# A two-layer perceiver on one core: the first cross attention's end merged with the convolution, and the later stages' beginnings by token tile

## The chip, the core and the metric

The kernel runs on one core of a Trainium2 chip. A core has four engines that compute and that wait for each other through semaphores only: TensorE (PE, matrix products into PSUM), VectorE (DVE), ScalarE (ACT) and GpSimd (POOL, which does not reach PSUM). SyncE (SP) issues the transfers. The metric is the time of one execution on the device in microseconds, lower is better.

## The reference

512 tokens of width 512 pass through two layers over a context of 8192 rows. Each line below is one stage of the kernel, all of it in float32:

```python
x = x + L0_xattn(layernorm(x), ctx)   # 16 heads, 8192 keys:  softmax(q k^T / sqrt(32)) v, then @ W_o.T
x = x + L0_attn(layernorm(x))         # dynamic convolution, taps 3, 7, 11, 21 by pairs of heads
x = x + L0_ffn(layernorm(x))          # ternary weights, conv of 3, silu
x = x + L1_xattn(layernorm(x), ctx)   # 16 heads, causal: only the first 512 keys are ever seen
x = x + L1_attn(layernorm(x))         # 16 heads, 512 keys
x = x + L1_ffn(layernorm(x))          # silu(gate) * up, down
```

The convolution, with its weights mixed from a learned kernel (`dyn`) and a fixed one (`base`):

```python
c = x_h @ Wc[h]
dyn = einsum("bnr,rk,rd->bnkd", c, A[h, :, :k], V[h])
alpha = sigmoid(alphas[h])
K_hat = alpha * dyn + (1 - alpha) * base[h, :k]
o_h = einsum("bnkd,bnkd->bnd", K_hat, windows(x_h, k))
...
out = concat @ W_out.T + b_out
```

## The kernel before

Every engine has a program of its own, written in the order in which its parts appear in the code; there is no scheduler. Waits are on counts of semaphores. P is 128, KT is 4 (tiles of 128 tokens or of 128 channels), HPG is 4 (heads in a group of 128 channels).

A product in which exactness matters is a split one (`split_product`, line 41): both sides are cut into a high part in the format fp32r (ACT, a copy) and the low rest (DVE or POOL, a subtraction), and three fast products stand for one. A plain float32 product is one call in the program and two records in the trace.

The stages, in order:

- `context_maxima` (to about 570 us): queries, keys and values, and the maximum of each row of scores.
- `context_mixing` (about 570 to 1112 us): 64 units, four groups of heads times 16 chunks of 512 keys. In a unit PE makes 16 tiles of scores (L671), ACT takes the exponential of each (L608, 512 columns), DVE adds the tiles up for the softmax's denominator (L637 and L640, 2048 columns each, seven in two units), and PE multiplies them with the values (L692). Every second unit PE sums DVE's totals over the partitions into one PSUM bank (`add_up`, L677). At a group's end DVE copies the mixed values out of PSUM into `O` (L644), and after the last one the denominators of all groups into `L` (L646). SP loads keys and values four units ahead (`load(n)`).
- End of the block: all engines meet, semaphores are cleared, and a second block begins.
- `finish_cross`: W_o and x are loaded, DVE inverts `L` (L778), PE spreads it over the channels of each head (L798, four calls), DVE scales `O` (L783), ACT and DVE cut it (L766, L786), ACT and POOL cut W_o (L763, L773), PE multiplies in a split product (48 calls at L41), DVE adds to x (L790). On DVE the gates of the convolution (`convolution_gates`, L1018 to L1030: the sigmoids, the scaled V and the scaled base) stand between the cuts and that addition.
- `dynamic_convolution`: PE forms the outer products of Wc and V (L1218, 16 calls), which ACT copies (L1096) before it takes the root of the layer norm (L1098). DVE ends the norm (`normalise`, L110 to L122), PE turns the tokens (L1223), and 48 split calls project them. Then the result is turned back (L1236), the sum of w1's magnitudes is formed (L856; DVE makes a mean of it, L861, after four of its first taps), the tokens are flipped (L1247), the bias of the output is put in place (L1251, four calls) and a ring of 16 steps runs: PE a banded product (L1278) and a product with the outer products (L1284), ACT a copy, DVE a product and an addition (L1193, L1196) and one or two taps (L1168).
- `ternary_ffn`, then, in a third block, two `attention_layer` (causal cross, tag `xc`; self, tag `sa`) and `gated_ffn` (`gu`, `gd`). Each begins alike: DVE normalises, ACT takes a root, PE turns 16 tiles of 128 x 128, ACT and DVE cut the result, and the first projection (48 calls at L41) starts when its weights are cut as well.

## Time and profile before

| what | us |
|---|---|
| median of 3 runs | 1688.36 (1687.66 to 1688.73) |
| the profiled execution | 1686.92, of which 1685.1 lie between its first and last instruction (the span) |
| PE busy | 1550.7 (92%) |
| DVE busy | 1308.0 (78%) |
| ACT busy | 1148.5 (68%) |
| POOL busy | 266.5 (16%) |
| mean granted clock of TensorE | 0.952 of full |

All times below count from the span's start. A busy share says little by itself: in `context_mixing` three engines are busy nearly all the time, and between the stages one waits for the other. There the order of the engines' rows in time tells what ends last.

### The profile page before, as it was taken

The page shows a single profiled execution, that of the slowest core. Times are in us where ns is not written, and L with a number is a line of the kernel's source. Part 1 is how long each engine was busy: PE and PEld are TensorE (multiplying, and loading weights), DVE is VectorE, ACT ScalarE, POOL GpSimd, SP SyncE. Part 2 cuts the span into 40 slices and gives each one's busy share as a digit, 9 for nine tenths or more (in the row PEclk, how much of TensorE's full clock was granted, in tenths as well). Part 3 has the DMA queues.
Part 4 walks back from the last instruction along what each step waited for, and adds up shares of the span by engine and source line. Part 5 has one row for each costly group of instructions (what it writes and reads, how often), then busy time and mean ns, then how long its engine had stood idle before and what let it go on. Part 6 is the DMA issues. An engine that isn't in the chain of part 4 may idle for free. (4 is left out here: it accounts for less than half of the span.)

```text
span 1685.1 us, 23894 instructions
## 1 busy us (share of the span) xinstructions
PE 1550.7 (92%) x8246; PEld 903.2 (54%) x8248; DVE 1308.0 (78%) x3127; ACT 1148.5 (68%) x2157; POOL 266.5 (16%) x280
## 2 busy tenths in 40 slices
PE   7999999999999999999999999978966677888798
PEld 5666666666666544444444444436554444644676
DVE  4777777777877699999999999976878675596542
ACT  4666666666666699999999999945676243574431
POOL 6224223323424300000000000031000310410000
PEclk9999999999999999999999999987987769979999
DMA  7442433424335775555555555345000821530420
GB/s 216 159 150 103 147 122 129 150 101 151 115 136 173 192 156 125 126 126 126 125 125 126 125 129 126 77 149 211 1 2 0 194 70 32 136 98 1 133 92 25
DMA packets 107838, 197.26 MB, mean 117 GB/s; under 512 B 9285, under 2 KB 15461, under 8 KB 107206
## 3 DMA queue, kind: packets, MB, share of 16 engines
q1 hardware_dynamic: 107718, 195.73, 40.8%
q8 instruction: 66, 1.08, 0.3%
q14 instruction: 54, 0.44, 0.1%
HBM read 128.36 MB, written 54.56 MB: 109 GB/s over the span
## 5 line engine op out<-in xcount | busy, mean ns | idle before, releaser
L608 ACT ACTIVATE mix_probs<-l0x_bank 128x512 f32<-128x512 f32 x1024 | 508.6, 628 | 24.5 <-PE l0x_bank L671 24.5
L415 DVE CUSTOM_DVE_ANT_0 cm_above<-l0x_bank,cm_above 128x256 f32<-128x256 f32 x1024 | 372.8, 420 | 115.0 <-ACT cm_above L351 115.0
L640 DVE TENSOR_TENSOR mix_psums<-mix_psums,mix_probs 128x2048 f32<-128x2048 f32 x192 | 440.1, 2292 | 20.7 <-ACT mix_probs L608 0.9
L351 ACT ACTIVATE cm_above<-l0x_bank 128x512 f32<-128x512 f32 x512 | 279.4, 600 | 113.6 <-PE l0x_bank L460 113.5
L671 PE MATMUL l0x_bank<-l0x_qs,mix_ks 98*128 98x512 f32 x1024 | 280.0, 414 | 0.0
L671 PEld LDWEIGHTS l0x_bank<-l0x_qs,mix_ks 98*128 98x128 f32 x1024 | 182.4, 188 | 163.9 <-ACT mix_probs L608 82.5
L692 PE MATMUL l0x_bank<-mix_probs,mix_v 128*32 128x512 f32 x2048 | 245.3, 597 | 0.0
L41 PE MATMUL l0x_bank<-cm_ctx,cm_wk 128*128 128x512 f32 x816 | 223.9, 411 | 0.8 <-POOL cm_ctx L274 0.8
L41 PE MATMUL l0x_bank<-cm_wv,cm_ctx 128*128 128x512 f32 x816 | 223.7, 410 | 0.0
L41 PEld LDWEIGHTS l0x_bank<-cm_ctx,cm_wk 128*128 128x128 f32 x816 | 143.1, 188 | 57.5 <-issue 32.4
L41 PEld LDWEIGHTS l0x_bank<-cm_wv,cm_ctx 128*128 128x128 f32 x816 | 143.3, 188 | 55.7 <-issue 31.2
L460 PE MATMUL l0x_bank<-cm_k_cut,cm_q_hi 32*128 32x512 f32 x1024 | 133.3, 494 | 0.3 <-DVE l0x_mxc L415 0.3
L692 PEld LDWEIGHTS l0x_bank<-mix_probs,mix_v 128*32 128x32 f32 x2048 | 56.7, 109 | 119.0 <-issue 105.1
L460 PEld LDWEIGHTS l0x_bank<-cm_k_cut,cm_q_hi 32*128 32x128 f32 x1024 | 52.7, 181 | 93.3 <-issue 86.9
L392 POOL CAST cm_ctx<-cm_ctx_raw 128x512 fp32r<-128x512 f32 x64 | 39.1, 611 | 327.1 <-DMA cm_ctx_raw<-ctxT 326.9
L941 POOL MEMSET dw_padded<- 32x275 f32 x1 | 0.3, 317 | 547.8 <-POOLq L94 547.8
L415 DVE DVE_READ_ACCUMULATOR2_ANT l0x_mxc<- 128x1 f32 x1024 | 84.9, 83 | 0.0
L394 POOL TENSOR_TENSOR cm_ctx<-cm_ctx_raw,cm_ctx 128x512 fp32r<-128x512 f32 x64 | 82.5, 1290 | 5.1
L637 DVE TENSOR_TENSOR mix_psums<-mix_probs 128x2048 f32<-128x2048 f32 x32 | 73.1, 2285 | 10.4 <-ACT mix_probs L608 10.4
L379 ACT COPY cm_v<-l0x_bank 128x512 f32<-128x512 f32 x68 | 39.9, 586 | 42.2 <-PE l0x_bank L41 42.2
L363 ACT CAST cm_k_cut<-l0x_bank 128x512 fp32r<-128x512 f32 x64 | 37.5, 586 | 39.4 <-PE l0x_bank L41 39.4
L430 DVE TENSOR_TENSOR cm_k_cut<-l0x_bank,cm_k_cut 128x512 fp32r<-128x512 f32 x64 | 43.9, 686 | 9.1 <-ACT cm_k_cut L363 9.1
(350 smaller groups left out, 1744.1 us busy)
## 6 DMA issues: line engine op xcount, KB each, us to landing
mix_ks<-ctx_keys SPq DMA_DIRECT2D x192, 256.0 KB, 4.2
ctx_keys<-cm_k_cut SPq DMA_DIRECT2D x34, 1024.0 KB, 4.3
cm_ctx_raw<-ctxT SPq DMA_DIRECT2D x34, 512.0 KB, 6.6
ctx_values<-cm_v SPq DMA_DIRECT2D x17, 1024.0 KB, 5.2
mix_v<-ctx_values SPq DMA_DIRECT2D x64, 256.0 KB, 2.6
w_raw<-L_ffn_w SPq DMA_DIRECT2D x8, 1024.0 KB, 9.8
at_ks<-ctx_keys SPq DMA_DIRECT2D x12, 256.0 KB
gu_raw<-L_ffn_w_gate SPq DMA_DIRECT2D x3, 1024.0 KB, 5.3
```

The costliest lines, as they stand in the source:

```text
L41: ins = pe.matmul(out, w(k), x(k), start=start and n == 0, stop=stop and n == 3 * steps - 1)
L351: nc.scalar.activation(above[n % MX_SLOTS][:], bank[:, b:b + 2, HALF:], ACT.Relu).then_inc(max_cut, 1)
L379: nc.scalar.copy(v[c % 2][:, :, t, :], bank[:, 6 + t % 2, :].rearrange("p (g d) -> p g d", g=KT)).then_inc(v_n, 1)
L394: nc.gpsimd.tensor_tensor(b[1][:, k, :], raw_k, f32(b[0][:, k, :]), ALU.subtract).then_inc(cut_lo, 1)
L415: nc.vector.tensor_tensor_reduce(out=rest, in0=bank[:, b + j, 0:HALF], in1=rest, scale=1.0, scalar=-FAR, op0=ALU.add, op1=ALU.max, accum_o ...
L430: nc.vector.tensor_tensor(k_cut[c % 2][1][:, m, :], bank[:, 6 + m % 2, :], f32(k_cut[c % 2][0][:, m, 0:CHUNK]), ALU.subtract).then_inc(k_l ...
L460: ins = nc.tensor.matmul(bank[:, b + j % 2, :], q_hi[part, g, P * t:P * t + P], k_cut[c % 2][0][part, g, HALF:], start=True, stop=True)
L608: nc.scalar.activation(probs[n % NPROBS][:, j, t, :], bank[:, i % RING, :], ACT.Exp, scale=SCALE).then_inc(ring_read, 1)
L637: nc.vector.tensor_tensor(total[:], p[:, :, 0, :], p[:, :, 1, :], ALU.add).then_inc(tile_added, 2)
L640: nc.vector.tensor_tensor(total[:], total[:], p[:, :, t, :], ALU.add).then_inc(tile_added, 1)
L671: nc.tensor.matmul(bank[:, i % RING, :], ks[n % NKV][0:KROWS, j, t * P:(t + 1) * P], qs[0:KROWS, n // CHUNKS, j, :], start=True, stop=True ...
L692: ins = nc.tensor.matmul(bank[DH * j:DH * j + DH, pv, :], v[n % NKV][:, t, DH * j:DH * j + DH], probs[n % NPROBS][:, j, t, :], start=(c == ...
```

## The change

**The end of the first cross attention.** The denominators of the first three groups no longer wait for the end. After the second unit of the last group DVE copies them to `L`; SP stores them, reads them back folded into 128 rows of 48, DVE inverts these, SP stores them and loads them spread over the channels in twelve transfers, and after units 55, 56 and 57 DVE scales three quarters of `O`. W_o and x are loaded during the mixing. The last group's mixed values are copied by ACT. The product with W_o is now a plain float32 one (16 calls) instead of a split one (48), and its first calls stand ahead of the last `add_up`. The two blocks are one. Cut W_in on DVE instead of POOL, load it during the mixing, take the exponentials of the gates right after the mixing's last one.

**The convolution.** The gates move behind the cut of the turned tokens on DVE, the outer products behind the projection on PE (their copies on ACT behind w1's magnitudes), and the four products that place the output's bias into steps 1 to 4 of the ring.

**The beginnings.** In `ternary_ffn` ACT takes the root ahead of the first cut of w2. In `xc`, `sa` and `gu` PE turns a tile of tokens as soon as it is normalised. In `xc` and `sa` two fills (L1681) move behind the tokens' cut; in `xc` DVE takes two of POOL's four subtractions on the first weight. In `sa` the first weight is loaded and cut before the layer ahead is done. `xc` and `sa` end with a root of one column (`root_table`), so that the next stage's table is in place. At the very start x comes in two transfers instead of four.

```diff
@@ context_mixing, SP
             for n in range(NKV, UNITS):
                 if n == CHUNKS:
                     after(sp, Q.second_keys + Q.second_values_stored)
+                    sp.dma_start(wo[:], rows(I["L0_xattn_W_o"])).then_inc(wo_in, 16)
+                    sp.dma_start(keep["x"][:], rows(I["x"])).then_inc(wo_in, 16)
+
+                if n == after_first + 6:
+                    sp.wait_ge(sums_read, 1)
+                    for j in range(HPG):
+                        sp.dma_start(sums_out[:, j, :], keep["L"][DH * j:DH * j + FIRST_GROUPS, :]).then_inc(sums_stored, 16)
+                if n == after_first + 7:
+                    sp.wait_ge(sums_stored, 16 * HPG)
+                    sp.dma_start(folded[:], sums_out.rearrange("g j t -> (g j t)").rearrange("(p f) -> p f", f=FOLD)).then_inc(folded_in, 16)
+                if n == after_first + 9:
+                    sp.wait_ge(folded_n, 1)
...
+                if n == after_first + 10:
+                    sp.wait_ge(sums_stored, 16 * HPG + 16)
+                    sp.wait_ge(rows_in, 16 * 2)
+                    for g in range(FIRST_GROUPS):
+                        for j in range(HPG):
+                            sp.dma_start(spread_sums[DH * j:DH * j + DH, g, :], inverse_out[g, j:j + 1, :].to_broadcast([DH, TOK])).then_inc(spread_in, 16)
                 load(n)
@@ finish_cross
-            outward_product(nc, pe, at, w, at_lo, w_lo, [ps_o[:, t, :] for t in range(KT)], projected)
...
+        def outward(g, tiles):
+            for t in tiles:
+                ins = nc.tensor.matmul(bank[:, t, :], O[:, g, P * t:P * t + P], Q.wo[:, g, :], start=(g == 0), stop=(g == last))
+                if g == last:
+                    ins.then_inc(projected, 1)
...
+        outward(0, range(KT))
+        Q.add_up(UNITS // SPAN - 1)
+        outward(1, range(KT))
+        outward(2, range(KT // 2))
+        pe.wait_ge(inverted, 1)
+        nc.tensor.matmul(bank[:, spread_bank, :], spread[:, last, :], L[:], start=True, stop=True).then_inc(spreaded, 1)
+        outward(2, range(KT // 2, KT))
+        pe.wait_ge(Q.scaled, last + 1)
+        outward(last, range(KT))
@@ finish_cross, DVE
+        after(dve, Q.sums_read + Q.sums_stored)
+        nc.vector.reciprocal(L[:], bank[:, Q.sums, :]).then_inc(inverted, 1)
+        for k in range(KT):
+            dve.wait_ge(c.w_hi, k + 1)
+            nc.vector.tensor_tensor(c.w[0][1][:, k, :], c.raw[:, k, :], f32(c.w[0][0][:, k, :]), ALU.subtract).then_inc(c.w_lo, 1)
+        dve.wait_ge(spreaded, 1)
+        dve.wait_ge(last_out, 1)
+        nc.vector.tensor_tensor(O[:, last, :], bank[:, spread_bank, :], O[:, last, :], ALU.mult).then_inc(Q.scaled, 1)
@@ attention_layer
+            weight = (lambda i: w[i % 2]) if cfg.cross else (lambda i: w[(i + 1) % 2])
+            BY_POOL = KT // 2 if cfg.cross else KT
...
-                after(sp, done)
+                after(sp, done if cfg.cross else room_free)
...
+                if not cfg.cross:
+                    after(act, probs_free)
+                    weights(0)
+                after(act, done)
                 root()
...
-                    pe.wait_ge(normed_n, NORM_ALL)
-                    for k in range(KT):
-                        for t in range(KT):
-                            ins = nc.tensor.transpose(bank[:, TURNED + k, P * t:P * t + P], normed[:, t, P * k:P * k + P], ident[:])
+                    for t in range(KT):
+                        pe.wait_ge(normed_n, NORM_ALL - KT + t + 1)
+                        for k in range(KT):
+                            ins = nc.tensor.transpose(turns(t)[:, k, :], normed[:, t, P * k:P * k + P], ident[:])
                         ins.then_inc(turned, 1)
```

**How the order moves.** TensorE, from the last values of the mixing to the projection of the convolution (`l0x_bank` is the mixing's PSUM, `l0o` the old product, `dc` the convolution). Before:

```order
L692 MATMUL l0x_bank<-mix_probs,mix_v 32x512 x16
L677 MATMUL l0x_bank<-mix_psums,mix_ones_at 32x512 x4
L2208 UNCONDITIONAL_BRANCH
L793 UNCONDITIONAL_BRANCH
L798 MATMUL l0o_ps_r<-top_L,top_spread 128x512 x4
L41 MATMUL l0o_ps_o<-l0o_w,l0o_at 128x512 x48
L1211 UNCONDITIONAL_BRANCH
L1218 MATMUL dc_ps_b<-dw_vs,dw_wc 128x128 x16
L1223 MATMUL dc_ps_a<-top_ident,dc_normed 128x128 x16
L41 MATMUL dc_ps_b<-dc_xt,dw_w 128x512 x48
```

The same place on TensorE in the change:

```order
L743 MATMUL l0x_bank<-mix_probs,mix_v 32x512 x16
L829 UNCONDITIONAL_BRANCH
L833 MATMUL l0x_bank<-mix_wo,top_O 128x512 x4
L728 MATMUL l0x_bank<-mix_psums,top_ones 32x512 x4
L833 MATMUL l0x_bank<-mix_wo,top_O 128x512 x6
L846 MATMUL l0x_bank<-top_L,top_spread 128x512
L833 MATMUL l0x_bank<-mix_wo,top_O 128x512 x6
L1241 UNCONDITIONAL_BRANCH
L1247 MATMUL dc_ps_a<-top_ident,dc_normed 128x128 x16
L41 MATMUL dc_ps_b<-dc_xt,dw_w 128x512 x48
L1260 MATMUL dc_ps_a<-dw_vs,dw_wc 128x128 x16
```

Four spreading calls became one, 48 calls became 16 of which four stand ahead of the last sum, and the outer products stand behind the projection.

VectorE in the last group of the mixing, in the change, from the copy of the denominators to the last addition but 24 (before, only L637 and L640 stand there, seven in two units):

```order
L686 COPY top_L<-l0x_bank 128x512
L676 TENSOR_TENSOR mix_psums<-mix_probs 128x2048
L679 TENSOR_TENSOR mix_psums<-mix_psums,mix_probs 128x2048 x6
L676 TENSOR_TENSOR mix_psums<-mix_probs 128x2048
L679 TENSOR_TENSOR mix_psums<-mix_psums,mix_probs 128x2048 x2
L689 RECIPROCAL mix_folded<-mix_folded 128x48
L679 TENSOR_TENSOR mix_psums<-mix_psums,mix_probs 128x2048 x4
L676 TENSOR_TENSOR mix_psums<-mix_probs 128x2048
L679 TENSOR_TENSOR mix_psums<-mix_psums,mix_probs 128x2048 x6
L694 TENSOR_TENSOR top_O<-mix_spread_sums,top_O 128x512
L676 TENSOR_TENSOR mix_psums<-mix_probs 128x2048
L679 TENSOR_TENSOR mix_psums<-mix_psums,mix_probs 128x2048 x2
```

Five instructions come in among the additions (two more of L694 follow), and the two copies that ended the stage on DVE are gone.

TensorE in the convolution between the projection and the third step of the ring, in the change (before, L1218 stood ahead of the norm and the four bias products in a row ahead of the ring):

```order
L1260 MATMUL dc_ps_a<-dw_vs,dw_wc 128x128 x16
L1266 MATMUL dc_ps_b<-top_ident,dc_xp 128x128 x16
L906 MATMUL dc_ps_a<-w_sums,top_ones 128x1 x4
L1277 MATMUL dc_ps_a<-dc_xtok,dw_mirror 128x512 x4
L1306 MATMUL dc_ps_a<-dw_band,dc_normed 64x138 x2
L1306 MATMUL dc_ps_a<-dw_band,dc_normed 64x148 x4
L1306 MATMUL dc_ps_a<-dw_band,dc_normed 64x138 x2
L1312 MATMUL dc_ps_b<-dc_xp,top_O 128x512
```

The sum of the magnitudes (L906), for which DVE waits at its mean, now stands behind the outer products.

## Rows read from the trace of the kernel before

**Rows 1.** Windows, end of the mixing: per engine busy us (instructions), granted clock, DMA.
```profile
973.00:1107.00 134.00, 133.93 (x844) 60.37 (x842) 129.01 (x58) 126.40 (x255) 0.00 (x0) 1.00 0.41 99
```

**Rows 2.** Timeline, end of mixing: start us, us, engine line, names, [idle before <-releaser].
```profile
1095.67 14.28 DVE L640 TENSOR_TENSOR mix_psums<-mix_psums,mix_probs 128x2048 f32<-128x2048 f32 x6
...
1103.29 3.64 PE L692 MATMUL l0x_bank<-mix_probs,mix_v 128*32 128x512 f32 x32
...
1110.00 1.07 PE L677 MATMUL l0x_bank<-mix_psums,mix_ones_at 128*32 128x512 f32 x8 [3.07 <-DVE mix_psums L640]
1111.13 0.69 DVE L646 COPY top_L<-l0x_bank 128x512 f32<-128x512 f32 x1 [0.59 <-PE l0x_bank L677]
```

**Rows 3.** Timeline of the old end of the attention, second block.
```profile
1113.29 3.35 DVE L778 RECIPROCAL top_L<-top_L 128x512 f32<-128x512 f32 x1 [1.47 <-PEq L94]
...
1125.04 11.17 PE L41 MATMUL l0o_ps_o<-l0o_w,l0o_at 128*128 128x512 f32 x48 [1.79 <-DVE l0o_at L786]
...
1132.59 2.77 DVE L1026 TENSOR_SCALAR dw_vs<-dw_vs,dw_sig 2x512 f32<-2x512 f32 x4
...
1135.85 2.46 DVE L790 TENSOR_TENSOR top_x<-l0o_ps_o,top_x 128x512 f32<-128x512 f32 x4
```

**Rows 4.** Timeline from the attention's end to the convolution's projection.
```profile
1138.37 6.14 PE L1218 MATMUL dc_ps_b<-dw_vs,dw_wc 2*128 2x128 f32 x32 [2.16 <-DVE top_x L790]
...
1145.27 0.18 DVE L119 RECIPROCAL dc_root<-dc_root 128x4 f32<-128x4 f32 x1 [3.76 <-ACT dc_root L1098]
1145.48 1.92 DVE L122 TENSOR_SCALAR dc_normed<-top_x,dc_mv,dc_root 128x512 f32<-128x512 f32 x4
```

**Rows 5.** Timeline of TensorE alone, the projection.
```profile
1152.62 13.28 PE L41 MATMUL dc_ps_b<-dc_xt,dw_w 128*128 128x512 f32 x48 [1.49 <-DVE dc_xt L1156]
```

**Rows 6.** Windows, two microseconds inside the projection.
```profile
1154.00:1156.00 2.00, 2.00 (x6) 1.58 (x5) 0.00 (x0) 1.90 (x3) 2.00 (x2) 0.50 0.00 0
```

**Rows 7.** Timeline of the convolution up to the ring.
```profile
1169.36 3.68 PE L1247 MATMUL dc_ps_a<-dc_xtok,dw_mirror 128*128 128x512 f32 x8
...
1170.52 7.84 DVE L1168 SCALAR_TENSOR_TENSOR dw_raw<-dc_xp,dw_based,dw_raw 128x512 f32<-128x512 f32 x10
...
1173.71 1.98 PE L1251 MATMUL dc_ps_a<-dw_b_out,top_ones 1*128 1x512 f32 x4 [0.68 <-ACT dc_normed L1113]
...
1181.28 0.69 DVE L1193 TENSOR_TENSOR dc_prod<-dc_ps_b,dc_ys 128x512 f32<-128x512 f32 x1 [2.93 <-PE dc_ps_b L1284]
```

**Rows 8.** Timeline, start of the ternary layer.
```profile
1232.88 1.99 ACT L874 ACTIVATE w_q<-w_raw,w_magic 128x2048 bf16<-128x2048 f32 x1
...
1234.99 0.18 DVE L119 RECIPROCAL tf_root<-tf_root 128x4 f32<-128x4 f32 x1 [2.03 <-ACT tf_root L1345]
```

**Rows 9.** Timeline, start of the cross attention.
```profile
1318.38 2.18 ACT L1643 CAST xcp_w<-xc_room 128x512 fp32r<-128x512 f32 x4 [1.02 <-DMA xc_room<-L_xattn_Wq]
...
1321.91 7.12 SPq L1599 DMA_DIRECT2D at_ks<-ctx_keys  x12
...
1324.74 11.44 PE L41 MATMUL xc_bank<-xcp_side,xcp_w 128*128 128x512 f32 x48 [1.49 <-DVE xcp_side L1687]
```

**Rows 10.** Timeline, start of the self attention.
```profile
1425.93 1.03 DVE L1681 MEMSET sa_mx<- 128x512 f32 x2 [0.39 <-DVE top_x L1949]
...
1429.84 1.28 ACT L1647 ACT_TABLE_LOAD   x1 [14.21 <-DVE sap_root L116]
...
1431.59 4.76 DVE L122 TENSOR_SCALAR top_O<-top_x,sap_mv,sap_root 128x512 f32<-128x512 f32 x4
1431.99 5.48 POOL L1625 TENSOR_TENSOR sap_w<-sa_room,sap_w 128x512 fp32r<-128x512 f32 x4 [63.72 <-ACT sap_w L1643]
1436.50 3.60 PE L1775 MATMUL sa_bank<-top_ident,top_O 128*128 128x128 f32 x16 [11.68 <-DVE top_O L122]
```

**Rows 11.** Timeline, start of the gated layer.
```profile
1564.06 2.18 ACT L2076 CAST gu_w<-gu_raw 128x512 fp32r<-128x512 int32 x4 [0.41 <-DMA gu_raw<-L_ffn_w_gate]
...
1571.01 11.46 PE L41 MATMUL gu_ps_g<-gu_xt,gu_w 128*128 128x512 f32 x48 [1.40 <-DVE gu_xt L2116]
```

381 lines of the change are left out of this document (193 added, 188 removed).

## The prediction, made before the change was run

> **What bounds the kernel now.** I read the windows of the mixing first, then the timeline from its end through the convolution, then the starts of the four later stages, each time asking which row the first projection waited for. Two kinds of stretch must be told apart. In the mixing PE is busy all of its 134 us, DVE 129 and ACT 126 [rows 1]: whoever gets more work there can lengthen it. DVE's additions stand 14.28 / 6 = 2.38 us apart with nothing between them and end at 1109.95, 3 us after PE's last product with the values (1106.93), and PE waits for them [rows 2]. Between the stages nothing runs beside the chain: from the last sum (1111.13) to the end of the additions to x (1138.31) lie 27 us [rows 2, 3], and each later stage pays norm, turning, cutting before its first product. These stretches are what the change shortens.
>
> **The end of the attention: -12.3 us.** Work added to a full engine first. In the last group DVE gets a copy of 512 columns, an inverse of 48 and three products of 512: four at 0.69 or a little less [rows 2] and 3.35 x 48 / 512 = 0.3 [rows 3], together about 2.8. As its additions leave no gap, I let all of it come through: the last addition ends at 1112.75. (If it hid, 0; the two copies at DVE's end go, but they lay behind the last addition.) PE runs on meanwhile. A plain float32 call of 512 columns costs 3.68 / 4, about 0.88 in a row without the last one's drain [rows 7], so 16 are 14.1 us against 11.17 for the split product they replace [rows 3]: dearer alone, but no cut of the mixed values stands ahead of them, and 12 of the 16 need only groups that were scaled before. PE's row: four calls from 1106.93 to 1110.45; a wait for the additions to 1112.75; the sum, 1.07, to 1113.8; six calls to 1119.1; the one spreading call to 1120.0; two to 1121.8; the last four to 1125.3. DVE's row: the inverse from 1113.9 (3.35 us) to 1117.25, four subtractions of W_in, which are new here, to 1120.0, the scaling of the last group behind the spreading call to about 1121. So PE's row is the later by under a microsecond, and what is late next if it shrinks is DVE. The last addition to x ends 0.7 after PE, at 1126.0, against 1138.31. W_o, x and W_in are loaded in the mixing, where the transfer engines are 41% busy [rows 1]; the end of the block lies inside this difference.
>
> **To the projection: -3.5 us and -1.8 us.** Before, ACT copied the outer products (PE's 6.14 us) ahead of the root, and DVE waited 3.76 us for it [rows 4]. With the products behind the projection ACT is free; 0.3 for the root itself stays. Next, the same 48 calls take 13.28 us here [rows 5] and 11.44 and 11.46 in the two later stages [rows 9, 11]; the granted clock stood at 0.50, that is 1.2 GHz, well into them [rows 6], and PE had been at the outer products, idle, turning, idle. The change leaves the pattern of the later stages, dense calls, a pause, turning, projection, so I take 11.44. The bounds are 0 and -1.8, and below I ask what happens if the clock stays low.
>
> **The convolution: +0.5 us.** At the projection's end PE now does the outer products. They take 6.14 us at half clock [rows 4], so between 3.1 and 6.1; near full clock I take 3.5. They cover the 0.8 us in which PE waited for DVE, so turning back, sum and flipping move by 2.7. DVE then waits 2.7 us longer for its mean, but behind the taps that follow (7.84 us for ten) it waited 2.93 us for the ring anyway [rows 7], so it enters the ring where it did. PE does too, about 1 us early: the four bias calls in front of it, from 1173.71 on [rows 7], 3.5 us, are gone and stand in steps 1 to 4, where PE is nearly full. DVE is the slower of the two in the ring's first half, so most of it hides; I charge 0.5, between -1 (all hides) and 3.5. The gates on DVE (their four scalings of V alone 2.77 us [rows 3]) end after the first projected tile is ready; each tile of the projection then lets DVE catch up some, and the rest lies in the longer wait for the mean. Nothing; 2 us if the mean were not late.
>
> How the gates fare depends on POOL, which subtracts W_out's low part beside them. The norm's four scalings take 1.92 us alone and 4.76 us when POOL subtracts [rows 4, 10]. The Trainium skill, page "SBUF — State Buffer", section "Who interferes with whom", has it that VectorE in its two-port modes and GpSimd hold a shared port pair for a whole instruction, so that the other blocks fully. The trace agrees, 4.76 against 1.92; by that rule the gates would grow by some 3 us and the sum come out near 1662, and without it stays.
>
> **The later starts: -10.6 us.** Ternary layer: ACT's first cut (1.99 us) leaves the place ahead of the root, DVE's wait of 2.03 us for it goes but for 0.2 [rows 8]: -1.8. The four cuts then end just as the first turned tokens come, so nothing comes back. Cross attention: the two fills and the tile order would bring 1 + 1.45 us, but ACT cannot cut W_q before it lands at 1318.38: 2.18 us, as much again for the tokens, 0.7 on DVE and 0.15 to PE make 1323.6, against 1324.74 [rows 9]; POOL's share, halved, is done by then. -1.1. Self attention: here the first weight is cut before the stage begins, so every step counts. Fills 0.95, table 1.3 (the root's activation then stands where the load stood), the norm 4.76 to 1.92 as POOL is done, -2.8, and turning from the first tile on, 1.92 - 0.48 = 1.45, as PE's 3.6 us for 16 tiles is the slower of the two [rows 4, 10]: -6.5. In ACT's row the early cut stands behind the old layer's last work and ends long before the stage. Gated layer: table and tile order would bring 2.7, but the weight lands at 1564.06 and ACT needs 2.18 twice, and DVE's eight subtractions of 0.62 follow it: about 1569.8 against 1571.01 [rows 11], -1.2.
>
> The table load is 1.28 us in its row [rows 10]. The Trainium skill, page "ScalarE: Activation LUTs", section "What ACT_TABLE_LOAD costs", puts a switch at about 2.66 us with the drain ahead of it. The trace has no such drain where ACT had been idle; by the page the sum would be 1.4 us lower, by the row it is as above.
>
> At the kernel's start x comes in two transfers and not four; DVE may start up to 1 us later, the weight behind it land up to 1 us earlier: 0.
>
> **Sum.** -12.3 - 3.5 - 1.8 + 0.5 - 1.8 - 1.1 - 6.5 - 1.2 = -27.7. The profiled execution, 1686.92, becomes 1659.2; it ran 1.4 under the median, and from the median of 1688.36 I get 1660.7.
>
> **The rivals.**
> The clock (20%). For: it fell after pauses of PE at every stage's start, and in one of them did not recover before the projection [rows 6]; PE's new wait of 2.3 us and the pauses before turning may leave it low. Against: the later starts recovered. If half the calls at the attention's end run at half clock (+3), the convolution's projection stays at 13.28 (+1.8) and one later start does the same (+1.8), it is 1667.
> Less work comes through (10%). DVE's 2.8 us hide in its few waits and the bias calls in the ring: -2.3 and -1.5 make 1657.
> The tile order brings nothing (8%), because norm and turning are bound by something that I don't see: +1.5 in the self attention, the clock aside +1 for each of the others: 1664.
> The mixing stalls (4%), which ends on the other side. SP puts twelve transfers ahead of the keys of unit 58, and DVE stops its additions after unit 55 until these have landed. Twelve such transfers take 7.12 us to issue [rows 9]; SP begins them some 15 us before DVE gets there, so about 4 us are spare. If they come later, DVE falls behind, and ACT, which may be two units ahead of the additions at most, stops as well. It must cost more than 28 us, over three units of 134 / 16 = 8.4 us, to be slower than before; four units give 1694. Against: keys are loaded four units ahead, and transfers are 41% busy.
> That the change does not do what it says shows in the rows as 1688.
>
> **How the numbers follow.** The forecast has 58%, on its own 1656 to 1665. With the rivals at 1657, 1664 and 1667 inside, and their edges, 1653 to 1668 leaves out under 2 in 10. A run can tell 0.2%, about 3.4 us, from no change; only the stall, or a sum of unseen costs above 24 us, gets there: faster 0.95, same 0.01, slower 0.04.
>
> **What would show it.** The last addition of the mixing near 1112.7 (1110 if DVE had slack); the last addition to x at 1126; no wait over 0.5 us for the root; the projection's 48 calls at 11.4 us from 1136.8 on; a wait of DVE for the mean of 2 to 3 us, and bias calls in the ring without one at L1223; a norm of 1.9 us in the self attention with its projection 6.5 us sooner after the layer ahead; 1.1 and 1.2 us in the other two. A wait of DVE for a transfer in the last group, or more than 16.6 us for its seven additions, would make the prediction wrong at its largest risk; a granted clock of 0.50 between 1113 and 1126 would move the time to 1663 or above.

## The result, and the profile after

| | before | after |
|---|---|---|
| median (range), us | 1688.01 (1687.57 to 1688.73), 4 runs | 1671.16 (1670.18 to 1671.76), 4 runs |
| ratio | | 0.9903, 95% interval 0.9890 to 0.9916 |
| span of the profiled execution, us | 1685.1 | 1670.0 |
| mean granted clock | 0.952 | 0.953 |

The change made the kernel 16.9 us faster. The forecast was 27.7 us, 1660.7 with a range of 1653 to 1668: the sign was right and the time lies above the range. At the end of the last addition to x the profiled execution of the change is 15.45 us ahead of that of the kernel before; what stands behind it takes 0.3 us longer (6.60 against 6.31), so that the spans differ by 15.1. Below, a span is that of one profiled execution, from its first to its last instruction, and the time of a first tile runs from a projection's first call to the first instruction on another engine that reads a result of it.

The end of the attention in the changed kernel, on VectorE and TensorE (start, us, engine, line, names, idle time before and what ended it), which answers to [rows 2, 3]:

```profile
1099.74 14.27 DVE L679 TENSOR_TENSOR mix_psums<-mix_psums,mix_probs 128x2048 f32<-128x2048 f32 x6
1108.88 3.70 PE L833 MATMUL l0x_bank<-mix_wo,top_O 128*128 128x512 f32 x8
1114.07 1.07 PE L728 MATMUL l0x_bank<-mix_psums,top_ones 128*32 128x512 f32 x8 [1.49 <-DVE mix_psums L679]
1115.20 3.36 DVE L816 RECIPROCAL top_L<-l0x_bank 128x512 f32<-128x512 f32 x1 [1.19 <-PE l0x_bank L728]
1121.18 5.31 PE L833 MATMUL l0x_bank<-mix_wo,top_O 128*128 128x512 f32 x12
1126.53 0.69 DVE L826 TENSOR_TENSOR top_x<-l0x_bank,top_x 128x512 f32<-128x512 f32 x1 [0.17 <-PE l0x_bank L833]
```

The last addition to x ends at 1127.22, against 1138.31 before and 1126.0 as forecast. The convolution, which answers to [rows 4, 5, 7]:

```profile
1130.76 0.18 DVE L119 RECIPROCAL dc_root<-dc_root 128x4 f32<-128x4 f32 x1 [0.33 <-ACT dc_root L1123]
1138.17 12.83 PE L41 MATMUL dc_ps_b<-dc_xt,dw_w 128*128 128x512 f32 x48 [1.49 <-DVE dc_xt L1184]
1140.37 3.81 DVE L1055 TENSOR_SCALAR dw_vs<-dw_vs,dw_sig 2x512 f32<-2x512 f32 x4
1150.94 3.83 PE L1260 MATMUL dc_ps_a<-dw_vs,dw_wc 2*128 2x128 f32 x32
1154.70 3.54 PE L1266 MATMUL dc_ps_b<-top_ident,dc_xp 128*128 128x128 f32 x16
1159.16 0.16 DVE L911 TENSOR_SCALAR w_mean<-dc_ps_a 128x1 f32<-128x1 f32 x1 [4.21 <-PE dc_ps_a L906]
1167.76 0.69 DVE L1223 TENSOR_TENSOR dc_prod<-dc_ps_b,dc_ys 128x512 f32<-128x512 f32 x1
```

The wait for the root is gone, the projection is hardly shorter, and turning back (L1266) takes 3.54 us. VectorE waits 4.21 us for the mean and then runs into the ring without a wait. The four later starts, which answer to [rows 8 to 11]:

```profile
1220.41 0.18 DVE L119 RECIPROCAL tf_root<-tf_root 128x4 f32<-128x4 f32 x1 [0.33 <-ACT tf_root L1374]
...
1306.05 2.18 ACT L1683 CAST xcp_w<-xc_room 128x512 fp32r<-128x512 f32 x4 [3.04 <-DMA xc_room<-L_xattn_Wq]
1307.74 2.57 DVE L1728 TENSOR_TENSOR xcp_w<-xc_room,xcp_w 128x512 fp32r<-128x512 f32 x2 [2.57 <-ACT xcp_w L1683]
1310.23 2.47 DVE L1733 TENSOR_TENSOR xcp_side<-xc_bank,xcp_side 128x512 fp32r<-128x512 f32 x4
1312.85 14.10 PE L41 MATMUL xc_bank<-xcp_side,xcp_w 128*128 128x512 f32 x48 [5.32 <-DVE xcp_side L1733]
...
1406.77 1.28 ACT L1959 ACT_TABLE_LOAD   x1
...
1420.41 1.92 DVE L122 TENSOR_SCALAR top_O<-top_x,sap_mv,sap_root 128x512 f32<-128x512 f32 x4
...
1554.42 12.93 PE L41 MATMUL gu_ps_g<-gu_xt,gu_w 128*128 128x512 f32 x48 [3.13 <-DVE gu_xt L2172]
```

In the cross attention VectorE cuts its half of the weight (L1728) before the tokens (L1733), and TensorE stands idle for 5.32 us. Its projection takes 14.10 us and the gated one 12.93, where 11.4 were seen before. The windows show why (each row: stretch, length, busy us and instructions of TensorE, its loads, VectorE, ScalarE and GpSimd, then the granted clock, the share of the transfer engines and GB/s); they are of the changed kernel:

```profile
578.50:581.50 3.00, 3.00 (x17) 0.59 (x16) 2.90 (x2) 2.60 (x6) 0.00 (x0) 0.51 1.07 199
1138.00:1140.00 2.00, 1.82 (x4) 1.49 (x5) 1.93 (x6) 2.00 (x4) 2.00 (x2) 0.50 1.04 406
1155.00:1158.00 3.00, 3.00 (x16) 3.00 (x15) 0.00 (x0) 2.15 (x4) 0.00 (x0) 0.50 0.52 150
1281.00:1284.00 3.00, 3.00 (x8) 0.86 (x7) 3.00 (x5) 2.26 (x2) 0.00 (x0) 0.50 0.00 0
1313.00:1318.00 5.00, 5.00 (x12) 3.94 (x13) 3.64 (x15) 0.00 (x0) 4.29 (x1) 0.50 1.10 237
1555.00:1557.00 2.00, 2.00 (x6) 1.62 (x5) 2.00 (x4) 1.98 (x4) 0.00 (x0) 0.50 0.71 177
```

In all six TensorE is busy and gets a clock of 0.50 or 0.51, that is 1.2 GHz: at the start of the mixing, in the convolution's projection, in turning back, in the ternary layer's second product, and in the first calls of the cross and the gated projection.

At the end of the attention, where the rival on the clock put nearly half of its cost, the clock was full:

```profile
1115.00:1127.20 12.20, 11.49 (x30) 4.86 (x26) 9.14 (x10) 0.00 (x0) 4.25 (x5) 1.00 0.33 99
```

Read stage by stage, with "start" for the first call of a stage's projection counted from the end of the stage ahead:

| step | forecast | measured |
|---|---|---|
| up to the last group of the mixing (same work) | 0 | +1.74 |
| end of the attention | -12.3 | -12.83 |
| last addition to x to the projection | -3.5 | -3.36 |
| the convolution's projection | -1.8 | -0.45 |
| rest of the convolution | +0.5 | +2.04 |
| ternary start; rest of the ternary layer | -1.8; 0 | -1.98; +1.04 |
| cross start; its first tile; the rest | -1.1; 0; 0 | +1.91; +2.43; +0.57 |
| self start; the rest | -6.5; 0 | -6.50; +0.03 |
| gated start; its first tile; the rest | -1.2; 0; 0 | -1.23; +1.47; -0.33 |
| sum | -27.7 | -15.45 |

### The profile page after: what moved, and what is told of

It reads as the page before. It is cut to its first block and busy times, and to the rows that moved or that the text cites. A ratio compares the mean times of both kernels' runs of the same rounds, so it can differ in the third digit from the quotient of the medians.

```text
span 1670.0 us, 23839 instructions
## 1 busy us (share of the span) xinstructions
PE 1553.4 (93%) x8224; PEld 900.7 (54%) x8226; DVE 1307.5 (78%) x3129; ACT 1144.5 (69%) x2152; POOL 253.0 (15%) x269
```

## The experiments

Numbers of one stage are read from the profiled execution of each kernel at the same rows as above. Where an edit is long, its fence tells it in short words instead of code.

| run | median (range), us | ratio to before on its chip (95%) |
|---|---|---|
| e1 seam only | 1677.81 (1676.96 to 1685.53) | 0.9928 (0.9903 to 0.9953) |
| e2 beginnings only | 1683.48 (1681.38 to 1684.18) | 0.9949 (0.9935 to 0.9964) |
| e3 W_q on GpSimd | 1671.29 (1670.30 to 1671.43) | 0.9878 (0.9861 to 0.9894) |
| e4 turned by channel | 1673.59 (1672.52 to 1675.62) | 0.9894 (0.9880 to 0.9909) |
| e5 the change again | 1671.00 (1669.11 to 1674.47) | 0.9879 (0.9854 to 0.9905) |
| e6 turning back first | 1672.61 (1669.67 to 1678.05) | 0.9890 (0.9861 to 0.9920) |
| e7 filler in two pauses | 1668.55 (1666.73 to 1671.89) | 0.9865 (0.9839 to 0.9890) |
| e8 filler ahead of turning | 1673.36 (1668.28 to 1675.15) | 0.9881 (0.9855 to 0.9910) |
| e9 ring entered early | 1672.81 (1670.63 to 1674.43) | 0.9906 (0.9883 to 0.9929) |
| e10 all together | 1668.47 (1667.48 to 1669.89) | 0.9881 (0.9863 to 0.9900) |
| e11 the change, third | 1670.52 (1667.93 to 1671.57) | 0.9891 (0.9871 to 0.9910) |
| e12 before, again | 1685.19 (one run) | |
| e13 padded rows | 1670.01 (1669.26 to 1672.14) | 0.9878 (0.9855 to 0.9900) |
| e14 three together | 1664.21 (1663.59 to 1664.98) | 0.9842 (0.9825 to 0.9860) |
| e15 the change, fourth | 1671.35 (1669.87 to 1672.59) | 0.9884 (0.9865 to 0.9902) |

e1 to e4 shared a chip, as did e5 to e8, e9 to e12, and e13 to e15. On these chips the kernel before spread over 1685.3 to 1700.2, so kernels of one chip are compared with each other.

Four stretches, each from a projection's first call to the stage's last addition, are used again and again below. In parentheses stands the first tile, the part of it up to the first result; us:

| execution | ternary | cross | self | gated |
|---|---|---|---|---|
| before, e12 | 64.7, 64.7 | 100.8 (3.1), 100.9 (3.1) | 117.3, 117.3 | 107.8 (3.1), 107.8 (3.1) |
| e1 | 64.7 | 103.0 (3.2) | 117.4 | 107.9 (3.1) |
| the change, first | 65.7 | 103.8 (5.6) | 117.3 | 109.0 (4.6) |
| e5 | 65.8 | 104.3 (4.6) | 117.4 | 109.2 (4.6) |
| e11 | 65.7 | 104.3 (4.5) | 117.3 | 109.2 (4.7) |
| e15 | 66.3 | 102.6 (5.0) | 119.8 | 109.3 (4.7) |
| e7 (filler) | 66.7 | 102.9 (3.2) | 120.2 | 106.5 (3.1) |
| e10 (filler) | 67.9 | 101.2 (3.2) | 117.3 | 106.8 (3.3) |
| e14 (filler) | 66.4 | 103.1 (3.2) | 117.3 | 106.8 (3.1) |

### e1, e2: each part alone

```diff
e1: -  the hunks of ternary_ffn, attention_layer and gated_ffn
e2: +  only these, on the kernel before
```

> The change without its four later beginnings: attention end, convolution and start of the kernel as changed, everything from the ternary layer on as before. By the trace of the change its own part stood 12.9 us ahead when the convolution ended (1229.8 against 1216.9), so 1688.0 - 12.9 = 1675.1 if all of that reaches the end. Theory 'the granted clock moves with the position in time': the later stages, though their code is the old one, lose or gain 1 to 2 us each against before, 1673 to 1677. Rival 'each stage has its own clock pattern, set by its order': they take what they took, 1675.1 within 0.5.

> The kernel before with only the four beginnings changed. In the change they brought -1.98 (ternary start), +1.05 (its second product), +1.9 (cross start), +3.0 (cross, behind its start), -6.5 (self), +0.2 (gated): about -2.2 us together, so 1685.8. If the losses behind the starts come from the beginnings' own order (a longer pause of TensorE ahead of the projection), the cross projection's first tile is ready 5.5 us after its first call again and the gated one's 4.5, and the time is 1685.8. If they come from where these stages fall in time, the first tiles come after 3.1 us as before, and the time is 1682 to 1683.

e1's second answer holds for three of the four later stages and fails for the cross attention. Its first tiles are those of before (cross 3.17 us, gated 3.10), and so are its ternary, self and gated layers within 0.1 us. But of the 13.7 us by which it was ahead at the convolution's end only 10.3 are left at its last addition: the cross attention started 0.69 us later than before and then took 2.2 us longer behind its first tile. The profiled run took 1676.96 us, not 1675.1, and the median is 1677.81. The later start comes in part from the first part of the change. That makes one block of two, and at the block's end, behind the ternary layer, GpSimd clears the semaphores of both in one go: 0.88 us, where it took 0.40 at the end of the attention and 0.52 here. All other engines wait, and W_q is issued 1.96 us behind the ternary layer instead of 1.48 (e2, which keeps the blocks apart, has 0.52 and 1.49). W_q also took 6.05 us to land and not 5.28; behind the landing 0.56 us of this came back. The 2.2 us are one of two lengths that this stretch has (97.5 to 98.5 or 99.8 to 99.9 us), and the change itself shows both.

e2's cross first tile came after 5.56 us and its gated one after 4.65, as in the change: the first answer holds for these rows. The median is 1683.48, between the two. So the late first tiles belong to the beginnings and need nothing of the first part; the span is 1682.4, 2.7 us under before. The mixing in e2, whose code is that of before, is 534.56 us from first to last addition against 533.15, so the loss at 578 is not the change's.

### e3: the cross weight's low part on GpSimd alone

```diff
-            BY_POOL = KT // 2 if cfg.cross else KT
+            BY_POOL = KT
```

> The change, but in the cross attention GpSimd takes all four subtractions on W_q again, as before. Theory 'VectorE's share of the weight stands ahead of the tokens': the tokens' subtractions start right behind ScalarE's first copy, and as GpSimd ends its four 5.2 us after it begins, the projection starts about 1 to 1.5 us earlier than in the change (4.0 to 4.5 after the turned tile was copied instead of 4.7), 1669.9. Rival 'the weight's landing alone set it' (6.27 us after its issue instead of 5.28): no difference, 1671.2. The projection still runs at half clock for its first 5 us in both.

```profile
1305.87 4.95 POOL L1654 TENSOR_TENSOR xcp_w<-xc_room,xcp_w 128x512 fp32r<-128x512 f32 x4 [5.52 <-ACT xcp_w L1683]
...
1307.79 2.48 DVE L1733 TENSOR_TENSOR xcp_side<-xc_bank,xcp_side 128x512 fp32r<-128x512 f32 x4 [3.02 <-ACT xcp_side L1692]
...
1310.88 13.27 PE L41 MATMUL xc_bank<-xcp_side,xcp_w 128*128 128x512 f32 x48 [3.75 <-POOL xcp_w L1654]
```

The projection starts 7.43 us behind the first turning instead of 8.99. That stretch holds the landing of W_q too, which varies (the four executions of the change have 8.99, 8.39, 8.38 and 8.90), so the clean measure begins at the first cut of W_q, which stands right behind the landing. From there to the projection the change takes 6.80 or 6.81 us in all four executions, and GpSimd alone takes 5.78 to 5.80 (e1, e3, e10, e14). Moving half the weight to VectorE costs 1.0 us, with no overlap between the groups. The median did not show it (1671.29, the rival's number): 2.3 us went in the self attention, where this execution had 115.64 us from its first tile to its end and the profiled one of the change 113.38.

### e4: turned by channel again in the last three stages

```diff
-    for t: wait(norm of tile t); for k: transpose(turns(t)[:, k], normed[:, t, k])
+    wait(whole norm); for k: for t: transpose(bank[:, k, t], normed[:, t, k])
```

> The change, but the cross, self and gated stages turn their tokens channel by channel behind the whole norm, as before. Theory 'turning early leaves TensorE a longer pause, and the clock is low when the projection starts': in the cross and gated stages the projection starts at the same distance from the stage's start (weights bind), but its first tile comes after 3.1 us instead of 5.5 and 4.5, a gain of 2.4 and 1.5; in the self attention turning starts 1.45 later and that is lost: together -2.4, 1668.8. Rival 'the clock goes by position in time': the gains don't come, 1.45 is lost, 1672.6.

Neither answer. From the norm's first row to the projection the self attention lost 1.41 us (10.70 against 9.29), as forecast. The cross attention had 12.89 against 13.03 and the gated layer 10.80 against 10.67: there turning by tile brings nothing, since weights bind: from the first cut of the weight to the projection it is 6.81 and 5.60 us, as in the change. But the clock was low at both projections' starts all the same (first tiles 4.95 and 4.51 us), so early turning alone is not its cause. The median is 1673.59.

### e5, e11, e15, e12: the same kernels again

```diff
(no edit)
```

> The changed kernel once more, nothing altered: a second profiled execution of the same instructions. Theory 'where the clock falls and rises is not set by the kernel alone': at least one of the five dips that cost something in the first execution (578 to 582, the first 4.5 us of the convolution's projection, turning back, the ternary layer's second product, the gated projection's start) is gone or another has come, and the span differs by 1 us or more. Rival 'the program's order fixes every dip': the same dips at the same places, the span within 0.3 us of 1670.0.

> The changed kernel a third time, for its spread and as the mark for the two kernels beside it. Where the first two profiled executions differed by their dips (convolution's projection 3.0 us longer in the second, cross projection 1.0 shorter), 'chance' says that this one has again another set, each of its stages at one of two or three values already seen. 'Fixed by the kernel' is out already.

> The changed kernel a fourth time as the mark for the run beside it: 1670 to 1671.5, its dips at one of the places and levels already seen (convolution's projection 12.8 or 15.8 us, cross first tile 4.5 or 5.6, gated 4.6).

> The kernel before once more, for a second profile. If the execution on which the sum was built was a lucky one, this one has dips that it had not: the mixing 1.2 us longer than 533.15 (first addition to last), the convolution's projection shorter or longer by about 1.5 to 3, and the span differs from 1685.1 by 1 to 4 us. If it was typical, every stage agrees within 0.2 us.

The convolution's projection on TensorE, first in e5, then in e15, then in e12:

```profile
1137.94 14.21 PE L41 MATMUL dc_ps_b<-dc_xt,dw_w 128*128 128x512 f32 x48 [1.49 <-DVE dc_xt L1184]
```

```profile
1136.56 11.44 PE L41 MATMUL dc_ps_b<-dc_xt,dw_w 128*128 128x512 f32 x48 [1.49 <-DVE dc_xt L1184]
1147.93 3.83 PE L1260 MATMUL dc_ps_a<-dw_vs,dw_wc 2*128 2x128 f32 x32
1151.69 2.95 PE L1266 MATMUL dc_ps_b<-top_ident,dc_xp 128*128 128x128 f32 x16
1156.00 5.33 PE L1277 MATMUL dc_ps_a<-dc_xtok,dw_mirror 128*128 128x512 f32 x8
```

```profile
1140.70 3.83 PE L1218 MATMUL dc_ps_b<-dw_vs,dw_wc 2*128 2x128 f32 x32 [0.79 <-DVE top_x L790]
1152.64 11.44 PE L41 MATMUL dc_ps_b<-dc_xt,dw_w 128*128 128x512 f32 x48 [1.49 <-DVE dc_xt L1156]
```

At the convolution's projection the same instructions take 12.83, 14.21, 12.81 and 11.44 us in four executions of the change, with the same pause of 1.49 us and the same turning ahead of them, and 13.28 and 11.44 in two of the kernel before. Before's outer products took 6.14 us in one and 3.83 in the other: the wait of 3.76 us for the root was a low clock in part, and in e12 the stretch from x to the projection is 12.0 us instead of 14.3. Against e12 the change gained 1.05 us there and not 3.36. The mixing was 536.70, 536.91, 536.71 and 535.40 us in the change, 533.15 and 534.23 before. Its last group takes 135.0 us in every execution with VectorE's new work and 132.7 or 132.8 without it: 2.3 us are the change's. The rest is the dip near 578: the three groups ahead take 400.4 or 400.5 us in the four executions without a dip (before, e1, e14, e15) and 401.4 to 401.9 in the thirteen with one. The spans were 1670.0, 1672.7, 1669.8 and 1670.8, and 1685.1 and 1683.4. Some dips are thus not fixed by the kernel; others are: the cross and gated first tiles were late in all four (4.51 to 5.56 and 4.57 to 4.65 us) and in neither execution of before (3.1). The ternary layer behind its projection's start was 1.0 to 1.6 us longer in all four too, which takes back half or more of what its start had won (64.7 us in all three executions with the old beginning, and in e9 with the new one).

e5 and e12 thus had the answer that dips are not fixed by the kernel. e11 repeated the first execution nearly row by row, the cross attention apart, so 'another set each time' is too strong. The 15.8 us in e15's text and the 3.0 in e11's are slips: e5's projection took 14.21 us, 1.4 more than the first execution's, and only the stretch from there to the ring is 3.0 longer. The medians say one thing more. Against the kernel before on its chip the change gained 22.5, 17.4 and 19.7 us (e5, e11, e15) and 16.9 in the first comparison. The kernel before varies more, by 6 to 13 us on a chip where the change varies by 3 to 5, and the forecast started from one of its fast executions.

### e7: work on TensorE in the pause ahead of two projections

```diff
                 turn()
+                if cfg.cross:
+                    for j in range(22):
+                        nc.tensor.transpose(bank[:, KT + j % KT, 0:P], normed[:, 0, 0:P], ident[:])
...
+                for j in range(20):
+                    nc.tensor.transpose(ps_g[:, j % 2, 0:P], normed[:, 0, 0:P], ident[:])
```

> The change with idle TensorE work added between turning and projection: 22 transpositions nobody reads in the cross attention, 20 in the gated layer. Theory 'the pause there (5.3 and 3.1 us) is what lets the clock fall for the projection': the granted clock is 1.00 at the projection's first call, the first tiles come after 3.1 us instead of 5.56 and 4.57, the time 3.9 lower, 1667.3. Rival 'the clock does what it does whatever TensorE is given': first tiles as in the change, 1671.2. Third possibility, the filler runs at half clock and is in the projection's way: cross 0.5 later, 1671.7.

TensorE in the cross attention and in the gated layer, and a window in each projection:

```profile
1308.28 2.56 PE L1829 MATMUL xc_bank<-top_ident,top_O 128*128 128x128 f32 x22
1313.35 11.44 PE L41 MATMUL xc_bank<-xcp_side,xcp_w 128*128 128x512 f32 x48 [2.50 <-DVE xcp_side L1733]
...
1557.03 11.46 PE L41 MATMUL gu_ps_g<-gu_xt,gu_w 128*128 128x512 f32 x48 [0.82 <-DVE gu_xt L2175]
```

```profile
1313.00:1316.00 3.00, 2.65 (x12) 2.19 (x13) 1.42 (x10) 0.00 (x0) 3.00 (x1) 1.00 1.16 256
1557.00:1560.00 3.00, 2.97 (x13) 2.44 (x14) 2.50 (x4) 2.98 (x5) 0.00 (x0) 1.00 0.69 185
```

First tiles after 3.14 and 3.13 us, projections of 11.44 and 11.46, clock 1.00. With such filler it was so in all three kernels that had it (e10: 3.17 and 3.26, e14: 3.17 and 3.10), and in none of the eleven executions with later beginnings of the change and without it (4.5 us and more): the clock at the projection's start depends on what TensorE does in the pause ahead of it. The pause's length alone does not tell it, as e4's gated projection shows, slow behind 1.58 us where before was fast behind 1.40. The same kernel's median is 1668.55 against 1671.00 for the change beside it; the ranges overlap, and of the 3.9 us forecast 2.5 arrived. The table above shows where. In the gated layer the whole gain lasts to the stage's end, 106.5 us against 109.0 to 109.3 in the change. In the cross attention it does not: 102.9 us against 102.6 to 104.3, since the rest of that stage had its long form (99.8 us). That the filler is worth anything there is not shown.

### e8: work on TensorE ahead of turning

```diff
+    for j in range(32): transpose(<turned bank>, ident, ident)     # convolution, cross, self, gated
     wait(norm); turn
```

> The change with 32 transpositions nobody reads on TensorE during the norm of the convolution, the cross, the self and the gated stage, ahead of turning. If work before the turning keeps the clock up, turning takes 2.0 to 2.2 us instead of 3.6 and the convolution's projection 11.4 instead of 12.8; worth about 1.4 + 1.4 in the convolution, 1.5 in the self attention, little in the other two starts, which wait for weights: 1667. If the filler itself runs at half clock (7 us for 32), it ends about 1 us behind the norm's first tile and costs 1 to 3 us: 1673.

Turning ran in 1.97 us in the convolution, whose projection then started 9.67 us behind x instead of 10.95. But 1.98 us of pause followed, the projection took 12.98, and the outer products 5.28: the ring was entered no sooner. The gated projection started 0.66 us later behind the norm's first row (11.33 against 10.67), but not because of the filler: its weight landed 5.93 us after its issue instead of 5.27, and from there to the projection it is 5.60 us as in all executions of the new beginning. Median 1673.36 against 1671.00, no gain.

### e6, e9: two orders for the convolution's middle

```diff
e6:  projection, turn back, w1.total, outer products, flips    (change: outer products, turn back, w1.total, flips)
e9:  projection, w1.total, outer products, turn back, flips
e9:  ACT: weights(1) behind the ring's first copy; bias calls in steps 1, 3, 5, 7 instead of 1 to 4
```

> The change, but in the convolution TensorE turns back and sums w1's magnitudes right behind the projection, and forms the outer products behind them. Theory 'the two-row outer products cost 3.8 us ahead of a sum that VectorE waits for, and leave the clock low for the turning back behind them': VectorE's wait for the mean falls from 4.2 us to under 0.8, turning back takes 2.0 instead of 3.5 us, VectorE enters the ring 1.5 to 2.5 us sooner; as the ring's first steps are then TensorE's (3.2 us a step with a bias call, against VectorE's 2.9), some of it is given back: 1 to 2 us, 1669.2 to 1670.2. Rival 'the ring's entry is bound by the flipped tokens': it moves by less than 0.5, 1671.

> The change, but w1's magnitudes are summed on TensorE ahead of the outer products, ScalarE takes its second rounding of w1 behind the ring's first copy instead of ahead of it, and the bias calls stand in steps 1, 3, 5, 7 of the ring. Theory 'two chains end together at the ring, VectorE's taps behind a mean that comes 4.2 us late, and ScalarE's 4.08 us of roundings ahead of its first copy; both must go': VectorE enters the ring 2 to 3 us sooner counted from the projection's end (16.8 us in the change), and with 2.7 us a step TensorE keeps up; the convolution from its projection's start takes 76 to 77 us instead of 79. Rival 'the flips bind the entry': it moves by less than 1 us.

Both expectations failed. In e6 the mean came 2.9 us sooner, but VectorE then waited 7.30 us: the outer products, now behind it, took 5.34 us and the flips 5.11, and the ring was entered 19.8 us behind the projection's end instead of 16.8. In e9 the mean came 4.4 us sooner and VectorE waited 4.32; the entry was 29.5 us behind the projection's start against 29.6, since TensorE's own row (outer products 5.4 with a wait of 0.41 for the mean, turning back 3.7, flips 4.1) sets it, and the ring took 51.4 us instead of 49.4. VectorE's late mean was thus not the only bound, as the change's row without a wait had suggested.

### e10: everything in one kernel

```diff
e9 + e3 + filler of 34 and 13 (convolution), 16 (cross), 18 (gated)
```

> Everything that the runs so far point to in one kernel: the ring as in the run beside this, W_q's low part on GpSimd alone, unread transpositions on TensorE in the pauses ahead of the cross (16) and gated (18) projection, and 34 ahead of the convolution's turning and 13 behind it. Theory: -2.5 (ring), -1.5 (W_q), -2.4 (cross clock), -1.5 (gated clock), -1.3 to -3 (convolution's turning and projection) against the change on the same chip, of which chance dips elsewhere may take 2: 1660 to 1664. Rival 'what is won ahead is lost again, since dips come by time': 1668 to 1671.

1668.47 against 1670.52 for the change beside it, with ranges that overlap: the rival's range, not the 1660 to 1664 of the theory. The convolution's projection ran at full clock (11.44), and then the outer products took 6.23 us and turning back 3.67, while the ring was as long as in e9: nothing was left of it. The cross and gated first tiles were at 3.17 and 3.26.

### e13: the outer products on all rows

```diff
-            self.wc = first.sb("wc", [2, KT, RANK, P], F32)
-            self.vs = first.sb("vs", [2, KT, RANK, P], F32)
+            self.wc = first.sb("wc", [P, KT, RANK, P], F32)
+            self.vs = first.sb("vs", [P, KT, RANK, P], F32)
...
-        nc.vector.tensor_scalar(va[:, t, :, :], vs[:, t, :, :], ...
+        nc.vector.tensor_scalar(va[0:2, t, :, :], vs[0:2, t, :, :], ...
```

> The change, but the two factors of the outer products lie in tiles of 128 rows, 126 of them zeros, so that the same 16 calls use all rows of TensorE. Theory 'the two-row calls let the clock fall for what comes behind them': the granted clock stays 1.00 through turning back, which takes 2.0 us instead of 3.5, and VectorE waits 2.7 instead of 4.2 us for the mean: 1.5 us shorter from the projection's start to the ring. Rival 'the clock falls there by the time since the projection': turning back takes 3.5 again, nothing changes. The scaling of V on VectorE stays at 2 rows; GpSimd's fills of these tiles cost the same.

```profile
1151.54 3.73 PE L1260 MATMUL dc_ps_a<-dw_vs,dw_wc 128*128 128x128 f32 x32
1155.11 1.91 PE L1266 MATMUL dc_ps_b<-top_ident,dc_xp 128*128 128x128 f32 x16
...
1157.85 0.16 DVE L911 TENSOR_SCALAR w_mean<-dc_ps_a 128x1 f32<-128x1 f32 x1 [2.20 <-PE dc_ps_a L906]
```

```profile
1155.00:1158.00 3.00, 3.00 (x28) 2.95 (x27) 0.80 (x2) 2.55 (x6) 0.00 (x0) 1.00 0.45 113
```

Turning back takes 1.91 us at a clock of 1.00, and VectorE waits 2.20 us for the mean: the theory's answer. From the projection's end the ring is entered after 14.75 us (e14 the same), where the change took 16.76 in two executions and 18.34 and 18.44 in the others. The median is 1670.01 against 1671.35 beside it, and the ranges overlap: the row shows the gain, the time of the kernel alone does not. With two rows the clock fell in the outer products or right behind them in all eleven executions that had these behind the projection in the order of the change or of e9, e10 (turning back 2.67 to 3.68 us); with 128 rows in neither of two. In e6, where the outer products stood behind turning back, turning back took 1.97 us and they and the flips behind them were slow. e14 and e15 are the closest pair: their projections ran alike (11.43 and 11.44 us from 1136.5 on), and turning back took 1.91 in e14 and 2.95 in e15, whose flips then took 5.33 instead of 3.68. TensorE in e14:

```profile
1147.80 3.73 PE L1260 MATMUL dc_ps_a<-dw_vs,dw_wc 128*128 128x128 f32 x32
1151.37 1.91 PE L1266 MATMUL dc_ps_b<-top_ident,dc_xp 128*128 128x128 f32 x16
...
1153.92 3.68 PE L1277 MATMUL dc_ps_a<-dc_xtok,dw_mirror 128*128 128x512 f32 x8
```

### e14: what helped, together

```diff
e13 + e3 + e7 with 18 instead of 22 transpositions in the cross attention
```

> The change with the padded rows, W_q's low part on GpSimd alone, and unread transpositions in the pauses ahead of the cross (18) and gated (20) projection. Theory: first tiles after 3.1 us in both, cross projection 7.4 us behind the norm's start, turning back 2.0 us: -1.5 -1.5 -2.4 -1.5 against the change on the same chip, of which the dips of the other stages may take 2: 4 to 7 us faster than the run beside it. Rival 'dips come back elsewhere': within 2 us of it.

```profile
1152.00:1155.00 3.00, 3.00 (x23) 2.52 (x22) 1.75 (x6) 2.11 (x5) 0.00 (x0) 1.00 0.66 185
1307.00:1310.00 3.00, 2.54 (x11) 2.09 (x12) 1.13 (x9) 0.00 (x0) 2.94 (x2) 1.00 1.20 303
1548.00:1551.00 3.00, 2.51 (x11) 2.07 (x12) 2.76 (x5) 2.96 (x5) 0.00 (x0) 1.00 0.59 132
```

1664.21 against 1671.35 for the change on the same chip, 7.1 us, and the ranges are 5 us apart. First tiles came after 3.17 and 3.10 us, the cross projection 7.75 us behind the first turning, and the ring was entered 26.2 us behind the projection's start (29.9 in e15). It beats both kernels. The two profiled executions are 8.9 us apart. Of these 3.7 lie in the convolution up to the ring and 2.5 in the gated layer. The cross attention starts 1.1 us sooner and then takes 0.5 us longer, so its filler shows no gain here either. Another 2.5 lie in the self attention, which no edit touches.

## Why the prediction was wrong

**What held.** The end of the attention: forecast -12.3, measured -12.83 once the 1.74 us that were lost before it are set apart. VectorE's extra work cost 2.33 us (535.48 in e1 against 533.15) and not 2.8, as each of its operations of 0.68 us widens the row of additions by 0.60 at most (2.81 us between two starts where 2.21 stood); all of it came through. TensorE's row went as written down, call for call, to 0.7 us ahead of the last addition. Twelve transfers stalled nothing. The ternary start (-1.98 against -1.8), the self start (-6.50 against -6.5) and the gated start (-1.23 against -1.2) were right by their own steps: norm 1.92 us, table load gone from the path, weight cut ahead. The way to the projection (-3.36 against -3.5) was right in its mechanism and lucky in its size: the wait of 3.76 us on which it rests is gone, but 2.3 us of it were a low clock in the one execution of before that I had read, and against e12 only 1.05 us are gained.

The sentence on the port pair (the Trainium skill, page "SBUF — State Buffer", section "Who interferes with whom"): it would have made the gates 3 us longer. Four scalings of V before and in the change, with the shortest, the median and the longest in ns:

```profile
L1026 DVE TENSOR_SCALAR dw_vs<-dw_vs,dw_sig x4: 467/468/1584, 1132.6 to 1134.9; 2x512 f32<-2x512 f32 x4
L1055 DVE TENSOR_SCALAR dw_vs<-dw_vs,dw_sig x4: 468/991/1582, 1140.4 to 1143.7; 2x512 f32<-2x512 f32 x4
```

A scaling takes 0.47 us alone and 1.49 to 1.59 beside a subtraction of GpSimd, so call by call the trace agrees. I had the count wrong and not the rule. The 2.77 us of before [rows 3] were not a time without GpSimd, as GpSimd's last subtraction ended at 1133.90 and one of the four stood beside it. In the change GpSimd ended at 1143.11 and two of the four stood beside it: 3.81 us, 1.0 longer. Nothing waited for them. The sentence on the table load: the Trainium skill's page "ScalarE: Activation LUTs", section "What ACT_TABLE_LOAD costs", would have made the self start 1.4 us better; the load moved away and the start came out as by the row of 1.28 us. In the change it stands right behind ScalarE's last copy (1406.13 + 0.62) at 1406.77 and again takes 1.28.

**What failed, in order of size.** The miss is 12.3 us by the rows, of which the table above is made, and some 11 by the medians.

First, the cross attention, -1.1 forecast and +4.9 measured. The step was "0.7 on DVE" and "POOL's share, halved, is done by then": I moved two subtractions of the weight to VectorE and did not put them in its row, where they stand ahead of the four on the tokens and end 2.57 us after they begin. From the landing to the projection I had 5.2 us and it took 6.8: 1.0 is this order, shown by e3, and 0.6 is missing from my sum whoever cuts the weight, since with GpSimd alone it is still 5.8. W_q landed 6.27 us after its issue instead of 5.28 (5.5 to 6.6 in all other executions), the 1.0 that I had taken as fixed. And it was issued 0.48 us later behind the ternary layer's end, since clearing the semaphores of the merged block holds all engines longer, a cost that I had put at nothing; e1 has it and e2 has not. The rest is the clock: with 5.32 us of pause instead of 1.49, the first tile came 2.43 us later. e7 shows that work in the pause prevents it.

Second, the clock as a whole. "The change leaves the pattern of the later stages, so I take 11.44" failed twice. The same pattern gave 11.4, 12.8 or 14.2 us in four executions (e5, e11, e15), so a row of one execution was no forecast. Nor was the 13.28 us of before a base: in e12 the same kernel took 11.44, and nothing was there to gain. And I looked for the clock only where I expected a gain, not where the change makes new pauses: the starts that wait for weights turn their work on other engines into idle time of TensorE. Of the 12.3 us the clock took 1.2 in the mixing, 1.35 in the projection, 1.5 in turning back, 1.0 in the ternary layer, 2.4 and 1.5 in the cross and gated first tiles, some 9 together. My rival for it, at 1667, had 6.6 us in three places. Two came true, the convolution's projection and a later start; the third and dearest, the end of the attention, ran at 1.00. That its number lies nearest to the result is in part luck.

Third, the rest of the convolution, +0.5 forecast, +2.04 measured. "DVE enters the ring where it did" missed by 1.4 us, because turning back ran at 1.2 GHz behind the outer products; e13 shows that it need not. VectorE's wait for the mean grew by 4.21 us, not 2.7, more than the 2.93 us that it had to spare. The bias calls cost 0.64 of it (ring to end 49.36 against 48.72), near the 0.5 charged.

The 1.74 us ahead of the last group were charged to nobody: 0.5 at the kernel's start, where other executions of both kernels vary as much (first projection between 13.31 and 14.70), and 1.2 for the dip near 578.

**What stays open.** What decides whether the clock dips at 578, and in the convolution's projection, which differ between executions of one kernel, and why the ternary layer's second product is slow behind the new start in all executions but e9. Why the gated projection ran slow in e4 with a pause of only 1.58 us is open for the same reason. The self attention has 113.4 or 115.6 us behind its first tile and the cross attention about 97.5 or 99.8, both lengths in executions of the change itself; what decides between them was not tested.

## What to carry to other kernels

Where a start waits for a weight, work taken off the other engines becomes a pause of TensorE ahead of its projection, and the clock can take back 1.4 to 2.4 us of its first tile. Filling that pause with work nobody reads was worth 2.2 to 2.8 us in the gated layer; read the stage to its end before you believe it, as in the cross attention nothing clear was left. Count the filler so that it ends before the weight does. When work moves to another engine, write it into that engine's row with its place, also where the total is shorter. Take the duration of a stretch near a change of clock from several executions, since one row can be 3 us off; that holds for the kernel before as much as for the change. Merging two blocks moves the clearing of their semaphores into one piece behind a later stage: it is not free there.
